# A recurrent layer and a top-2 expert layer: offsets, casts, row copies, setup and hand-over in a new order, the last routing in seven pieces, first-layer weights of tiles 2 to 9 by SyncE

**Profiler page.** The page is one execution under the profiler, slowest core; times in us unless marked ns, Lnnn a source line. Parts: engine busy times, 40 slices in busy tenths (PEclk is TensorE's granted clock), DMA queues, the critical chain, the costliest instruction groups (busy, mean ns, idle before and its releaser), DMA issues.

```text
span 326.1 us, 5241 instructions
## 1 busy us (share of the span) xinstructions
PE 274.4 (84%) x1287; PEld 214.9 (66%) x1287; DVE 228.6 (70%) x729; ACT 219.0 (67%) x474; POOL 204.4 (63%) x241
## 2 busy tenths in 40 slices
PE   1689999699779985887969999999999999992910
PEld 1335664446465653776959899999999999940400
DVE  3833599839584875966987789888888888700880
ACT  2516464765454474679967899999999999910480
POOL 3405347067887877740677787777777777771680
PEclk9999999989969999599998999999999999996975
DMA  4994100001111115325774556556556555315951
GB/s 87 319 331 115 35 1 0 0 0 36 41 58 41 49 41 174 130 99 165 236 268 140 200 192 216 190 182 221 202 178 221 195 167 204 113 56 206 357 170 57
DMA packets 31365, 46.39 MB, mean 142 GB/s; under 512 B 5096, under 2 KB 23024, under 8 KB 31336
## 3 DMA queue, kind: packets, MB, share of 16 engines
q1 hardware_dynamic: 25620, 35.97, 33.6%
q0 software_dynamic: 4832, 9.97, 9.3%
q10 hardware_dynamic: 884, 0.12, 0.2%
HBM read 16.99 MB, written 13.86 MB: 95 GB/s over the span
## 4 chain that ended last, share of the span: by engine, by line
POOL 39%; PE 22%; issue 14%; DVE 13%; ACT 5%; DMA 3%; DVEq 1%; ACTq 0%; POOLq 0%; SPq 0%
POOL results_d L460 28%; POOL slots_d L454 8%; PE bank L1092 4%; PE bank L1040 3%; PE bank L1071 2%; PE bank L1041 2%; PE bank L1042 2%; PE bank L1072 2%; PE bank L1073 2%; PE bank L1182 1%; PE bank L1057 1%; POOL early L485 1%; DMA logs<-in_L_attn_nu_log_dram 1%; PE bank L1029 1%; DMA rows<-results_d 1%
## 5 line engine op out<-in xcount | busy, mean ns | idle before, releaser
L460 POOL DMA_INDIRECT results_d<-work,dest x87 | 92.1, 1058 | 26.5 <-issue 26.5
L454 POOL DMA_INDIRECT slots_d<-rows,slot_i x64 | 65.6, 1026 | 31.3 <-issue 18.2
L940 DVE TENSOR_TENSOR h_l<-h,h_h 128x384 fp32r<-128x384 f32 x116 | 65.0, 560 | 15.4 <-ACT h_h L605 12.7
L600 ACT ACTIVATE h<-bank,buse 128x384 f32<-128x384 f32 x116 | 67.9, 586 | 8.1 <-DVE h_l L940 5.0
L1040 PE MATMUL bank<-h_h,wuse 128*128 128x384 f32 x116 | 45.0, 388 | 5.0 <-DVE h_l L940 5.0
L1040 PE MATMUL bank<-xbt_h,wuse 128*128 128x384 f32 x116 | 41.2, 355 | 0.7 <-ACT h L600 0.4
L1041 PE MATMUL bank<-xbt_l,wuse 128*128 128x384 f32 x116 | 40.5, 349 | 0.0
L1042 PE MATMUL bank<-xbt_h,wuse 128*128 128x384 f32 x116 | 40.4, 348 | 0.0
L1041 PE MATMUL bank<-h_l,wuse 128*128 128x384 f32 x116 | 39.6, 342 | 0.0
L1042 PE MATMUL bank<-h_h,wuse 128*128 128x384 f32 x116 | 39.6, 341 | 0.0
L531 ACT ACTIVATE h<-bank 128x512 f32<-128x512 f32 x32 | 18.8, 597 | 22.7 <-PE bank L1042 22.1
(11 more groups left out here) (198 smaller groups left out, 549.0 us busy)
## 6 DMA issues: line engine op xcount, KB each, us to landing
wuse<-fw SPq DMA_DIRECT2D x29, 512.0 KB
late<-slots_d SPq DMA_DIRECT2D x29, 195.0 KB
fw<-in_L_ffn_W_dram SPq DMA_DIRECT2D x16, 256.0 KB, 6.1
work<-in_L_attn_x3d_dram SPq DMA_DIRECT2D x8, 256.0 KB, 5.4
rows<-results_d SPq DMA_DIRECT2D x4, 512.0 KB, 4.9
work<-results_d SPq DMA_DIRECT2D x4, 512.0 KB, 8.0
out_dram<-fw SPq DMA_DIRECT2D x8, 256.0 KB, 2.3
slots_d<-zeros SPq DMA_DIRECT2D x9, 195.0 KB, 6.1
```

The costliest lines, as they stand in the source:

```text
L454: pool.indirect_dma_start(out=slots_d, out_offset=bass.IndirectOffsetOnAxis(ap=slot_i[:, k, i:i + 1], axis=0), in_=rows[:, k, i, :], in_of ...
L460: pool.indirect_dma_start(out=results_d, out_offset=bass.IndirectOffsetOnAxis(ap=dest[:, SQ * g + q:SQ * g + q + 1], axis=0), in_=yo[:, g ...
L600: act.activation(h32[:, b % 2, 0:SLOTS], H_PS[b % 2][:, 0:SLOTS], ACT.Gelu, bias=buse[:, k, b:b + 1]).then_inc(sm["gelu_b"], 1)
L940: dve.tensor_tensor(ht_l[b], h32[:, b % 2, 0:SLOTS], ht_h[b].bitcast(F32), ALU.subtract).then_inc(sm["hbl_ready"], 1)
```

**Old kernel.**

| | before |
|---|---|
| time, median of 3 runs | 329.77 us (328.82 to 332.23) |
| profiled execution, time | 328.72 us |
| profiled execution, span | 326.1 us |
| PE busy | 274.4 us (84%) |
| DVE busy | 228.6 us (70%) |
| ACT busy | 219.0 us (67%) |
| POOL busy | 204.4 us (63%) |
| chain that ended last | POOL 39%, PE 22%, issue 14%, DVE 13%, ACT 5%, DMA 3% |
| granted TensorE clock, mean | 0.934 |

**Computes.**

```python
# layer 1: x is [16, 256, 128], states 32, hidden 512
lam = exp(-exp(nu_log) + 1j * exp(theta_log))
gamma = sqrt(1 - abs(lam) ** 2)
Bu = einsum('bld,nd->bln', x, gamma[:, None] * (B_re + 1j * B_im))
states = scan over l of: s = lam * s + Bu
y = real(einsum('bln,mn->blm', states, C_re + 1j * C_im)) + x @ D_mat.T
z = gelu_tanh(y @ W1) @ W2
x = layernorm(x + (x + sigmoid(res_logit) * z))

# layer 2: experts 8, top 2, hidden 512
weights, indices = top_k(softmax(x @ Wg), 2)
for e in range(8):
    h = gelu_erf(x @ FW1[e] + fb1[e])
    out += (h @ FW2[e] + fb2[e]) * cw[:, e:e + 1]     # cw: weight of e where e was chosen, else 0
x = layernorm(x + out)
```

**Patch.**

- Setup: GpSimd clears `zeros` first of all; TensorE runs six products of zeros before its first transposes and two more between the product with `D_mat` and the other two of the first `outputs`, which now takes its three products in the order x, qc, qs. ScalarE loads the table of the sine by hand ahead of its first copies. `inputs(0)` comes before the transposes of chunk 1, and `y_low(0)` behind the small setup operations.
- Casts of the expert weights to their high parts: 3 by ScalarE before chunk 0, 4 in each of chunks 0 and 1, and the last 5 by GpSimd; the reciprocal roots of chunks 0 to 2 move in its order.
- The second copy of the rows (`rows[:, 1]`) of chunks 0 to 5 by a DMA of SyncE instead of a copy on ScalarE, with a semaphore for each group; the rest stay on ScalarE.
- Routing in the chunks: exponents and `offsets` come before `route_hits`. The copy of the weights of tile 0 moves up in the last chunk.
- The last group's routing and the last table of tiles are cut into seven pieces, placed inside steps 0 to 4; before, they stood in four pieces ahead of steps 0, 1, 3 and 5.
- The first-layer weights of tiles 2 to 9 are copied by SyncE's DMA (512 KB each) instead of VectorE.

```diff
 TAILS = 4
+ROWS_BY_SP = 6
+FIRST_BY_SP = range(2, 10)
+CASTS_BY_ACT = (3, 4, 4)
...
             pre_a h_act z_ready r_ready st_ready mv_ready ve_ready rstd_ready nmr_ready
-            rt_ready row0_ready row1_ready lg_ready lg_sb
+            rt_ready row0_ready lg_ready lg_sb
             hits_ready rank_ready rank_sb xin_ready xex_ready routed route_ready
...
         xb_loaded = [sem(f"xb_loaded{i}") for i in range(2)]
+        w1_loaded = [sem(f"w1_loaded{i}") for i in range(2)]
         w2_loaded = [sem(f"w2_loaded{i}") for i in range(2)]
...
         y_loaded = [sem(f"y_loaded{i}") for i in range(NCH)]
+        row1_ready = [sem(f"row1_ready{i}") for i in range(NG)]
         stored = sem("stored")
...
             return BOUNDS.index(c) - 1 if c in BOUNDS[1:] else None
+        def group_of(c):
+            return next(g for g in range(NG) if c < BOUNDS[g + 1])
...
+            for c in range(ROWS_BY_SP):
+                sp.wait_ge(sm["row0_ready"], c + 1)
+                sp.dma_start(rows[:, 1, QT * c:QT * (c + 1), 0:D], rows[:, 0, QT * c:QT * (c + 1), 0:D]).then_inc(row1_ready[group_of(c)], 16)
             def load(g, k):
...
                              fw[:, bass.ds(e, 1), 2 * H:4 * H].rearrange("p a h -> p (a h)").bitcast(F32)).then_inc(w2_loaded[g % 2], 16)
+            def first_weights(g):
+                e = sp.value_load(experts[0:1, g:g + 1], min_val=0, max_val=E - 1)
+                wait(sp, sm["preb_ready"], HB * (g - 1))
+                sp.dma_start(wuse[g % 2][:, 0:2, :].rearrange("p a h -> p (a h)").bitcast(F32),
+                             fw[:, bass.ds(e, 1), 0:2 * H].rearrange("p a h -> p (a h)").bitcast(F32)).then_inc(w1_loaded[g % 2], 16)
...
                         second_weights(g - 1)
+                    if g in FIRST_BY_SP:
+                        first_weights(g)
                     if TAILS <= g < TAILS + E // 2:
...
         def _(pool):
+            pool.memset(zeros[:], 0.0).then_inc(sm["zero_ready"], 1)
             pool.memset(ident[:], 0.0).then_inc(sm["pool_link"], 1)
...
             pool.tensor_tensor(sgl[:, 1:2], base_e[:, 0:1], exps[:, 2:3], ALU.pow).then_inc(sm["sig_exp"], 1)
-            pool.memset(zeros[:], 0.0).then_inc(sm["zero_ready"], 1)
             pool.memset(ones[:], 1.0).then_inc(sm["pool_link"], 1)
...
                 e, a = divmod(n, 2)
+                if n >= sum(CASTS_BY_ACT):
+                    pool.wait_ge(fw_loaded[e], 32)
+                    pool.tensor_copy(fw_part(e, a, 0), fw_part(e, a, 1).bitcast(F32)).then_inc(sm["fw_hi"], 1)
                 pool.wait_ge(sm["fw_hi"], n + 1)
...
                     pool.wait_ge(sm["routed"], g + 1)
-                    pool.wait_ge(sm["row1_ready"], BOUNDS[g + 1])
+                    pool.wait_ge(row1_ready[g], 16 * (BOUNDS[g + 1] - BOUNDS[g]))
                 for i in range(t0 + a, t0 + b):
...
+            pool.wait_ge(sm["y_lo"], 1)
             for n in range(NFW):
-                if n in (4, 8, 12):
-                    norm(n // 4 - 1)
+                if n in (7, 13):
+                    norm((7, 13).index(n))
                 weights_low(n)
+            norm(2)
             for g in range(NG - 1):
-                dispatch(g, 0, 4)
+                at = (5, 4, 4)[g]
+                dispatch(g, 0, at)
                 norm(2 * g + 3)
-                dispatch(g, 4, 8)
+                dispatch(g, at, 8)
                 if 2 * g + 4 < NCH:
...
                 last.then_inc(sm["row0_ready"], 1)
-                act.wait_ge(sm["row0_ready"], c + 1)
-                act.copy(rows[:, 1, QT * c:QT * (c + 1), 0:D], rows[:, 0, QT * c:QT * (c + 1), 0:D]).then_inc(sm["row1_ready"], 1)
+                if c >= ROWS_BY_SP:
+                    act.wait_ge(sm["row0_ready"], c + 1)
+                    act.copy(rows[:, 1, QT * c:QT * (c + 1), 0:D], rows[:, 0, QT * c:QT * (c + 1), 0:D]).then_inc(row1_ready[group_of(c)], 16)
...
                     x_copy(c + 2)
-                if 4 * c < NFW:
-                    weights_high(4 * c)
-                    weights_high(4 * c + 1)
+                cast = [n for n in range(NFW) if sum(CASTS_BY_ACT[:c + 1]) <= n < sum(CASTS_BY_ACT[:c + 2])]
+                for n in cast[:2]:
+                    weights_high(n)
                 if c + 1 < NCH:
                     y_high(c + 1)
-                if 4 * c < NFW:
-                    weights_high(4 * c + 2)
-                    weights_high(4 * c + 3)
+                for n in cast[2:]:
+                    weights_high(n)
                 if c >= 1:
...
             act.dma_start(bst[:, H:H + D], fb2).then_inc(sm["bias_loaded"], 16)
+            act.preload_act_table_set("trig_and_small")
             act.dma_start(logs[:, 2:3], bass.AP(tensor=res_logit.tensor, offset=0, ap=[[0, P], [1, 1]])).then_inc(sm["res_loaded"], 16)
...
             act.preload_act_table_set("gelu_apprx_tanh_and_others")
+            for n in range(CASTS_BY_ACT[0]):
+                weights_high(n)
             y_high(0)
...
-            dve.wait_ge(sm["cs_ready"], 1)
             dve.wait_ge(sm["gam_ready"], 1)
             link(dve.tensor_scalar(gam[96:P, :], gam[96:P, :], -1.0, None, ALU.mult))
+            dve.wait_ge(sm["cs_ready"], 1)
             dve.tensor_scalar(tin[0:64, :], cs[0:64, 0, :], gam[0:64, 0:1], None, ALU.mult)
...
                     route_weights(ended)
+                if c == NCH - 1:
+                    first_weights()
                 if c >= 1:
...
                     route_choice(g, 1)
+                    route_exponents(g)
+                if c >= 1:
+                    offsets(c - 1)
+                if g is not None:
                     route_hits(g)
...
                     y_low(c + 1)
-                if c >= 1:
-                    offsets(c - 1)
-                if g is not None:
-                    route_exponents(g)
                 if c + 2 < NCH:
...
                 if c == NCH - 1:
-                    first_weights()
+                    dve.wait_ge(sm["pre_a"], HB * NCH)
+                    weights1(1, 1, held[1])
                 residual(c)
...
                 dve.wait_ge(sm["fw_lo"], NFW)
-                dve.wait_ge(sm["route_ready"], 2)
+                dve.wait_ge(sm["route_ready"], 1)
                 held.extend(expert_of(g) for g in range(2))
...
                 weights2(0, 0, held[0])
-                dve.wait_ge(sm["pre_a"], HB * NCH)
-                weights1(1, 1, held[1])
...
             def route_tiles(n):
+                tile_counts(n)
+                tile_tables(n)
+            def tile_counts(n):
...
                 link(dve.tensor_tensor(step_e, origin[:, 1, 1:E + 1], origin[:, 1, 0:E], ALU.subtract))
+            def tile_tables(n):
+                a, b = begins[n], ends[n]
+                M, tail = b - a, n == PHASES - 1
+                total, whole, left, upto, under, moved, step_e, use = (tl[:, i, :] for i in range(8))
                 link(dve.tensor_tensor(cmp[:, 0:M, :], jio[:, 0, 0:M].rearrange("p (m a) -> p m a", a=1).to_broadcast([P, M, E]),
...
-            y_low(0)
             dve.wait_ge(sm["sig_exp"], 1)
...
             dve.tensor_copy(fbias[:, :, :].rearrange("p e b -> p b e"), H_PS[0][:, 0:E * (HB + 1)].rearrange("p (b e) -> p b e", e=E)).then_inc(sm["fbias_ready"], 1)
+            y_low(0)
             turn_in(1)
...
                         dve.tensor_tensor(ht_l[b], h32[:, b % 2, 0:SLOTS], ht_h[b].bitcast(F32), ALU.subtract).then_inc(sm["hbl_ready"], 1)
-                        if b == 0 and far:
+                        if b == 0 and nxt and g + 1 in FIRST_BY_SP:
+                            held.append(expert_of(g + 1))
+                        if b == 0 and far and g + 2 not in FIRST_BY_SP:
                             held.append(expert_of(g + 2))
...
                             meta(g + 1, 1 - k)
-                        if b == 3 and far:
+                        if b == 3 and far and g + 2 not in FIRST_BY_SP:
                             weights1(g + 2, k, held[g + 2])
+                        if (g, b) in pieces:
+                            pieces[g, b]()
...
-            def last_choice():
+            def first_choice():
                 route_choice(NG - 1, 0)
                 offsets(NCH - 1)
-                route_choice(NG - 1, 1)
+            def last_hits():
                 route_hits(NG - 1)
+                route_exponents(NG - 1)
             def last_slots():
-                route_exponents(NG - 1)
                 route_ranks(NG - 1)
...
             def last_tiles():
-                route_tiles(PHASES - 1)
+                tile_tables(PHASES - 1)
                 dve.wait_ge(sm["route_ready"], PHASES)
-            walk(dve, MT, step, {0: last_choice, 1: last_slots, 3: lambda: route_weights(NG - 1), 5: last_tiles})
+            pieces = {(0, 0): first_choice, (0, 1): lambda: route_choice(NG - 1, 1), (0, 3): last_hits, (1, 1): last_slots,
```

(27 more changed lines are left out.)

**Predicted.** GpSimd's queue and the tiles on TensorE were taken to end nearly together; setup 4.5 us, chunks 3 us and 3 us on either path move both by about 10.5 us, 329.8 - 10 = 319.8 us; predicted 319.5 us, range 312.5 to 327.

**After the run.** The kernel now needs 3.7% less time.

The changed kernel took 318.0 us (median of 4 runs, 316.59 to 319.12) against 329.29 us for the kernel before in the same comparison. The ratio is 0.9634, with a 95% interval of 0.9592 to 0.9676: 11.3 us or 3.7% faster.

What follows compares the result with a forecast made beforehand.

Steps and rivals of the forecast that it cites:

- Setup, 4.5 us: Setup before the chunks: table load of 1.16 us gone, 2.5 us from output products, 0.8 us from small operations; together 4.5 us.
- Chunks, 3 us: Routed chunks: casts on GpSimd and earlier offsets thin stalls around the late first dispatch and the next reciprocal root; 3 us.
- Tiles, 3 us for TensorE: Tile steps: the 2.26 us stall before 169.02 us goes, with some slow clock after it; 3 us for TensorE.
- Last dispatch 3 us earlier through the seven pieces: GpSimd's last dispatch, which waited 12.78 us for routing weights: choice in two pieces and weights a step earlier give some 3 us.
- The risk that was named: Last group's dispatch: eight 512 KB transfers crowd DMA, weights come 1 us or more late, GpSimd's casts slow VectorE; 334 us.

**Why the prediction was right in its time, and wrong in three of its steps.**

**The time and the sign were right.** 319.5 us was forecast (its terms add up to 319.8 us), with 312.5 to 327, and 318.0 us was measured. The sum behind it, 4.5 us for the setup, 3 us for the chunks and 3 us for the tiles or for the last dispatch, came out near the total only by luck, because misses cancel: TensorE stood 10.75 us ahead at the last chunk, where setup and chunks were forecast to give 7.5 us, and from there on it lost 2.6 us, where 3 us more were forecast.

**The main cause** is the pace of the routed chunks, and two parts of the change carry it together. In the kernel before, GpSimd reached the reciprocal root of chunk 3 at 84.83 us, 7.2 us after its variance at 77.62 us, because eight indirect DMAs of the first dispatch stood ahead of it, and that dispatch had itself waited until 73.63 us for the last low part of the expert weights. ScalarE's rows, two table loads and the next gelu hung on the root, and TensorE was busy for 6.18 of 10 us. In the changed kernel the casts of the weights are done early, the dispatch starts at 63.49 us and the root at 76.58 us, 3.4 us after its variance; TensorE is busy in all of the 10 us around it. The variance and the root, before and then changed (timelines of DVE and POOL):

```profile
77.62 0.17 DVE L715 TENSOR_SCALAR var_e<-mv 128x4 f32<-128x4 f32 x1
84.83 1.05 POOL L444 TENSOR_TENSOR rstd<-var_e,mhalves 128x4 f32<-128x4 f32 x1
...
73.15 0.17 DVE L746 TENSOR_SCALAR var_e<-mv 128x4 f32<-128x4 f32 x1
76.58 1.05 POOL L469 TENSOR_TENSOR rstd<-var_e,mhalves 128x4 f32<-128x4 f32 x1
```

With the casts put back on ScalarE, and with them the old order of VectorE's routing operations and the row copies on ScalarE, the kernel took 328.2 us, 10.2 us more than the changed one and within 0.4% of the kernel before. With the casts alone put back it took 320.6 us, with the order and the row copies alone 320.3 us. So the two are not additive. The root's delay by itself is not the whole of it either: with the casts alone put back it was 7.2 us again, and TensorE idled for 2.6 us there. The other part lies one chunk earlier: with both put back the rows and the table load of chunk 3 came so late that TensorE idled for 1.2 of 3 us and then ran at a granted clock of 0.50, and the next chunk began 4.3 us later than with the casts alone put back. How much of these 4.3 us is idle time and how much the clock, which also differs between traces of the same chunks, was not isolated.

**Setup, 4.5 us: right.** The forecast read the table load of 1.16 us on the chain, three pairs of slow products and small operations in the hand-over. (The 0.86 us that it set against the first pair's 2.08 us stand in a row of the third pair; the first pair takes 0.86 us on the later chain as well.) The low part of y of chunk 0, the operation of VectorE that its hidden layer waits for, came 4.25 us earlier, and with the setup alone put back the kernel took 323.5 us, 5.5 us more by the medians and 6.9 us by the ratios. This holds with the chunks as changed; with both chunk parts put back and the new setup kept, about 1 us of all was left, although the chunks began 4.5 us earlier. The chain from the dispatches to the tiles had taken it up: the last chunk's low part was still 4.1 us ahead, but tile 3 came at 147.89 us, against 148.77 us before. The trace shows where: the copy of the weights of tile 0, which the change moved up into the last chunk, stands there ahead of the statistics of chunk 6, whose variance came 9.6 us behind that low part instead of 7.3 us; GpSimd waited for it, and the second half of the third dispatch began only 1.8 us earlier than before. No run put that copy back alone.

**Chunks, 3 us: the mis-sized term.** The forecast named a right wait, the root behind half a dispatch behind the low parts, but priced it as thinning stalls. The rows were there to size it: variance at 77.62 us, root at 84.83 us, and TensorE at 6.18 of 10 us with a clock of 0.88 behind it. From the first to the last chunk's low part the changed kernel gained 6.5 us (7.7 and 8.1 us in two other traces of the same chunks), and undoing both parts measured 10.2 us at the end, where the copy of the weights of tile 0 counts too.

**Tiles, 3 us for TensorE: wrong.** The forecast had the tiles gain by the cut of the last routing and its tables into pieces. The stall of 2.26 us before 169.02 us did go, but the pieces put idle times of 0.69 and 1.21 us into steps 3 and 4, and new waits for loads of slots came, 5.6 us behind the first tile against 1.8 us before, beside 4.15 us ahead of it. TensorE's lead shrank from 12.2 us at tile 0 to 8.1 us at tile 9 and at the end. One part of this is the dispatch of the third group, which GpSimd runs back to back and which therefore lets tile 3 in only 9.7 us earlier. The other is the steps up to tile 9, 37.2 us against 35.5 us before: SyncE issues a load, two weight copies and two clearings in turn, 6.97 us from load to load, where a later step of TensorE takes about 4.9 us. With the first-layer weights back on VectorE those steps took 34.4 us. Of the 2.8 us at most 1.4 us could reach the end, as GpSimd's sends would then have been the limit, and the time of 318.07 us shows none of it.

**Last dispatch 3 us earlier through the seven pieces: wrong.** It came 12.2 us earlier, but 10.1 us of that stood at the first dispatch already, and with the four old pieces it started 80.8 instead of 80.1 us behind the first. With them the kernel took 318.8 us, which can't be told from 318.0 us; the times alone would allow 3 us, the trace shows 0.7 to 1.5 us.

**The risk that was named**, crowded DMA engines that bring weights late, happened only in small: waits for `wuse` transfers total 0.6 us in the changed kernel. The price of the eight transfers was SyncE's time to issue them. The other half of that risk, VectorE slowed by GpSimd's casts, showed as well: the low part of y of chunk 3 came 16.9 us behind that of chunk 2, against 15.6 us with the casts put back on ScalarE.

**What to carry to other kernels.**

Where an engine takes its work in one fixed order, look for short operations that others wait for behind long batches: compare the time at which their input is ready with the time at which they start, and then ask what of the slowest engine's work hangs on them. The difference alone is not the price: one of 7.2 us stood in a kernel that lost all of the chunks' gain and in one that lost 2.6 us. Undo suspected causes together as well as one by one: two parts that looked worth 2.6 and 2.3 us were worth 10.2 us together. And when transfers are moved to another queue to free an engine, count what that queue issues in one step against the length of the step.

**What the runs showed of the hardware.**

Small operations of VectorE are stretched by GpSimd's work beside them. In the kernel before, the same two-input product of 128 x 64 elements took

```profile
49.31 0.22 DVE L793 TENSOR_TENSOR early<-early,rev 128x64 f32<-128x64 f32 x1
...
50.85 1.26 DVE L793 TENSOR_TENSOR early<-early,rev 128x64 f32<-128x64 f32 x1
```

(timeline of DVE) first ahead of and then beside the subtractions on POOL, four of which run from 50.77 us in 5.01 us. A reduction, with one input, took its 0.22 us at 52.15 us beside them. Both kernels show such operations at up to 1.32 us; in the changed kernel they stand beside GpSimd's casts and subtractions, and chunk 3's low part of y came 16.9 us behind chunk 2's, against 14.8 us before the change and 15.6 us with the casts put back. That the difference is this stretching was not isolated. The Trainium skill says in "GPSIMD Engine Reference", section Specifications, that GpSimd's SBUF interfaces are shared with VectorE, with contention for instructions with two SBUF inputs; by that rule, the trace agrees.

In the setup of the kernel before, the pairs of fp32 products of the first outputs took 1.3 to 2.1 us while the profile's granted clock reads 1.00 for that stretch; in the changed kernel, with products of zeros ahead of them, they took 0.9 to 1.1 us, and with the whole setup put back 1.3 to 2.1 us again. That clock column did not show the slow start there, the durations did. No run took out the products of zeros alone.
